# Attention: the probabilities' product with the reciprocal sum in an accumulating form, and the new keys' part on GpSimd

**Profile.** The page is one execution under the profiler, slowest core; times in us unless marked ns, Lnnn a source line. Parts: engine busy times, 40 slices in busy tenths (PEclk is TensorE's granted clock), DMA queues, the critical chain, the costliest instruction groups (busy, mean ns, idle before and its releaser), DMA issues. The chain is left out here.

```text
span 2776.6 us, 56685 instructions
## 1 busy us (share of the span) xinstructions
PE 2513.6 (91%) x16162; PEld 2177.5 (78%) x16162; DVE 1894.9 (68%) x4176; ACT 1593.2 (57%) x4495; POOL 1446.8 (52%) x1236
## 2 busy tenths in 40 slices
PE   6999999999988888888888888888888888999998
PEld 4555877877876888888888888888888886777776
DVE  6434555555512899999999999999999996232221
ACT  2224666666633777777777777777777775222221
POOL 6402777776721666666666666666666660101011
PEclk9999999999998999999999999999999999999999
DMA  3211333333343677777777777777777774323230
GB/s 114 80 57 57 96 97 107 94 94 110 94 148 116 237 250 253 258 253 253 241 245 252 250 258 259 242 240 249 253 259 252 257 272 173 112 78 111 78 110 22
DMA packets 366640, 484.72 MB, mean 175 GB/s; under 512 B 35552, under 2 KB 274400, under 8 KB 363888
## 3 DMA queue, kind: packets, MB, share of 16 engines
q1 hardware_dynamic: 310768, 315.59, 34.2%
q0 software_dynamic: 37376, 134.76, 14.2%
q10 hardware_dynamic: 18432, 33.56, 3.1%
HBM read 391.50 MB, written 92.27 MB: 174 GB/s over the span
## 5 line engine op out<-in xcount | busy, mean ns | idle before, releaser
L1049 POOL TENSOR_TENSOR klo<-kst,khi 128x544 fp32r<-128x544 f32 x512 | 688.3, 1345 | 377.8 <-ACT khi L1162 375.4
L1169 ACT ACTIVATE p_sb<-p_sb,negm 128x544 f32<-128x544 f32 x512 | 381.3, 745 | 336.7 <-DVE negm L1257 317.2
L1118 PE MATMUL psO<-pT,vst 128*128 128x128 f32 x4096 | 542.4, 276 | 0.0
L1118 PEld LDWEIGHTS psO<-pT,vst 128*128 128x128 f32 x4096 | 499.2, 192 | 0.0
L1103 PE MATMUL psTp<-ident,p_sb 128*128 128x128 f32 x2048 | 317.8, 278 | 165.4 <-DVE pn_sb L1274 165.4
L1269 DVE TENSOR_SCALAR p_sb<-p_sb,rtot 128x512 f32<-128x512 f32 x512 | 420.7, 822 | 18.2
L1103 PEld LDWEIGHTS psTp<-ident,p_sb 128*128 128x128 f32 x2048 | 233.0, 141 | 198.3 <-DVE pn_sb L1274 193.0
L1257 DVE CUSTOM_DVE_ANT_0 p_sb<-psS,mask 128x544 f32<-128x544 f32 x512 | 364.0, 711 | 0.9 <-PE psS L50 0.6
L48 PE MATMUL psS<-khi,qhi 128*128 128x272 f32 x1024 | 340.5, 333 | 16.2 <-POOL klo L1049 16.1
L1162 ACT ACTIVATE khi<-kst 128x544 fp32r<-128x544 f32 x512 | 330.6, 646 | 1.5 <-DMA kst<-kTn_dram 1.5
L48 PE MATMUL psP<-whi,xThi 128*128 128x512 f32 x768 | 315.7, 411 | 12.5 <-ACT stage L833 8.8
(11 more groups left out here) (186 smaller groups left out, 4827.8 us busy)
## 6 DMA issues: line engine op xcount, KB each, us to landing
kst<-kT_dram SPq DMA_DIRECT2D x1024, 128.0 KB
qT_dram<-stage SPq DMA_DIRECT2D x128, 256.0 KB, 2.3
qst<-qT_dram SPq DMA_DIRECT2D x64, 512.0 KB, 6.2
oT_dram<-oT ACTq DMA_DIRECT2D x128, 256.0 KB, 5.0
raw<-oT_dram SPq DMA_DIRECT2D x32, 1024.0 KB, 6.1
wraw<-wqkv_dram SPq DMA_DIRECT2D x12, 1024.0 KB, 5.0
kTn_dram<-stage SPq DMA_DIRECT2D x32, 256.0 KB, 2.3
vn_dram<-stage SPq DMA_DIRECT2D x32, 256.0 KB, 2.0
```

Of the source, the lines that this page charges most:

```text
L1049: nc.gpsimd.tensor_tensor(klo[:, h, :].rearrange("p (k n) -> p k n", n=PSIZE), kst[i][:, :, h, :], khi[:, h, :].rearrange("p (k n) -> p k ...
L1118: mm = pe.matmul(out[:, l % G4, :], vst[i][:, c, h * HD:(h + 1) * HD], pT[l % 4][:, c * P:(c + 1) * P], start=(l % G4 == 0 and c == 0), st ...
L1169: nc.scalar.activation(p_sb[:, h, :], p_sb[:, h, :], ACT.Exp, bias=negm[:, h:h + 1], scale=-1.0, accum_out=tot[:, h:h + 1]).then_inc(e_rea ...
```

**Timings so far.**

- median of 3 runs: 2778.72 us (2777.34 to 2780.63)
- span of the profiled execution: 2776.6 us
- TensorE busy: 2513.6 us (91%)
- VectorE busy: 1894.9 us (68%)
- ScalarE busy: 1593.2 us (57%)
- GpSimd busy: 1446.8 us (52%)

**Computes.**

```python
q = _rope(_rmsnorm(q, q_norm_w), pos)
k = _rope(_rmsnorm(k, k_norm_w), pos)
kc = k_cache[block_table].reshape(bsz, L, HK, D)      # L = 512, HK = 8, D = 128
vc = v_cache[block_table].reshape(bsz, L, HK, D)
k_all = jnp.concatenate([kc, k], axis=1)
v_all = jnp.concatenate([vc, v], axis=1)
...
scores = jnp.einsum('bqhd,bkhd->bhqk', q, k_all) * SCALE
scores = jnp.where(valid[:, None, None, :], scores, -1e+30)
probs = jax.nn.softmax(scores, axis=-1)
o = jnp.einsum('bhqk,bkhd->bqhd', probs, v_all)
```

**Change tried.** The product over the 512 cached columns also adds up its output (into `p_sum`, which nothing reads). The product over the 32 new columns leaves VectorE: GpSimd does it for four heads in one instruction, with a semaphore of its own, which the transpose of the four heads' new part waits for. The wait for the next scores moves between the reciprocal and the product.

```diff
@@ gpsimd
+            def norm_new(g, l):
+
+                m, h = g * STEPS + l, l % NH
+                four = slice(h - G4 + 1, h + 1)
+                pool.wait_ge(p_ready, m + 1)
+                nc.gpsimd.tensor_tensor(pn_sb[:, four, :], p_sb[:, four, L:W],
+                                        rtot[:, four].unsqueeze(2).to_broadcast([P, G4, S]), ALU.mult)\
+                    .then_inc(pn_ready, 1)
+
             def group(g, last):
                 for l in range(STEPS):
+                    if l % G4 == 0 and (l + G4 - 1 < STEPS or not last):
+                        norm_new(g, l + G4 - 1)
                     if l + SPLIT < STEPS or not last:
                         low(g, l + SPLIT)
@@ tensor, transposes
                     pe.wait_ge(s_ready, m + 1 if last and l == STEPS - 1 else m + 3)
+                    pe.wait_ge(pn_ready, g * QUADS + l // G4 + 1)
@@ vector
-            def norm(g, l):
+            def norm(g, l, scored):
 
                 m, h = g * STEPS + l, l % NH
                 dve.wait_ge(e_ready, m + 1)
+                if not zero(m, NH):
+                    dve.wait_ge(pn_ready, (g * QUADS + l // G4) - 1)
                 nc.vector.reciprocal(rtot[:, h:h + 1], tot[:, h:h + 1]).then_inc(r_ready, 1)
+                if scored:
+                    scores_done(g, l + 2)
                 dve.wait_ge(r_ready, m + 1)
-                nc.vector.tensor_scalar(p_sb[:, h, 0:L], p_sb[:, h, 0:L], rtot[:, h:h + 1], None, ALU.mult)
-
-            def norm_new(g, l):
-
-                h = l % NH
-                nc.vector.tensor_scalar(pn_sb[:, h, :], p_sb[:, h, L:W], rtot[:, h:h + 1], None, ALU.mult)\
-                    .then_inc(p_ready, 1)
+                nc.vector.tensor_scalar(p_sb[:, h, 0:L], p_sb[:, h, 0:L], rtot[:, h:h + 1], None, ALU.mult, ALU.add,
+                                        accum_out=p_sum[:, h:h + 1]).then_inc(p_ready, 1)
@@ vector, group
-                        norm(g, l + AHEAD - 2)
-                        if ahead:
-                            scores_done(g, l + AHEAD)
-                        norm_new(g, l + AHEAD - 2)
+                        norm(g, l + AHEAD - 2, ahead)
                     if ahead:
                         least(g, l + AHEAD)
```

More of the change, by code:

```diff
@@ L915, in attention @@
         rtot = sb("rtot3", [P, NH])
+        p_sum = sb("p_sum", [P, NH])
         p_sb = sb("p_sb", [P, NH, W])
@@ L942, in attention @@
         p_ready = sem("a_p_ready")
+        pn_ready = sem("a_pn_ready")
         pT_mm = sem("a_pT_mm")
@@ L1292, in _ @@
                 if l > 1:
-                    norm(0, l - 2)
-                    norm_new(0, l - 2)
-                scores_done(0, l)
+                    norm(0, l - 2, True)
+                else:
+                    scores_done(0, l)
                 least(0, l)
```

**Predicted.** VectorE and TensorE were taken to pace each other in attention. VectorE's 320 us saving exceeds TensorE's idle time, so the gain is capped at about 165 us; four fifths, 134 us, gives 2645 us, range 2618 to 2695 us.

**After the run.** Run time went down by 3.1%.

The changed kernel takes 2692.5 us (2688.4 to 2695.3) against 2778.0 us: ratio 0.9686, 95% interval 0.9673 to 0.97. The profiled execution spans 2693.5 us. The whole gain lies in attention.

A forecast was written before the change was run, and what follows sets the result against it.

The forecast's parts named there:

- TensorE's 165.4 us of idle time ahead of the transposes: In attention, TensorE's idle time ahead of the probabilities' transposes, ended by VectorE's small product; capped the gain at about 165 us.
- the accumulating form is not held up by GpSimd: VectorE's accumulating product over 512 columns was assumed not to be held up by GpSimd, unlike the plain products.
- Its price: VectorE's accumulating product of 512 columns: about 0.67 us plus 77 ns to read the sum, in all 0.75 us.
- VectorE saves 0.63 us a head: VectorE's two products, about 1.38 us a head, become one of 0.75 us; over 512 heads this saves 320 us.
- three reasons for expecting less than the whole 165 us: VectorE stays close behind TensorE; mask and low queries still meet GpSimd; the transpose of four heads also waits for GpSimd.
- the whole allowance of about 31 us: The part of TensorE's 165 us not expected as gain, since about four fifths, 134 us, was forecast.
- The failed step: GpSimd, waiting a good part of its time, takes 128 products of about 0.32 us, 41 us, due over one head later.
- the prediction's own way to a slower kernel: GpSimd's new product behind two 1.345 us subtractions at 128 groups: TensorE waits 344 us against 165 saved, about 2960 us; slower 0.04.

**Why the prediction held its range and missed part of the gain.**

The main cause of the measured 86 us: VectorE's plain products of the probabilities waited for GpSimd's subtractions (they make the low parts of the keys), TensorE waited for VectorE ahead of its transposes, and no plain product is left in any head. TensorE's wait there went from 165.4 to 0.4 us. Shown by the form alone: with the accumulating form on both products and nothing moved to GpSimd, the kernel took 2634.0 us against 2778, and the product of 32 columns took 237 to 250 ns where its plain form, with the large product accumulating, took 234 to 2423. Shown from GpSimd's side: cutting the subtraction to 256 of its 544 columns brought 152 us where the small product was plain and 13 us where it accumulated. The form alone thus gave 144 us; the changed kernel is 58 us slower than that, and TensorE waits 97.5 us for the product that went to GpSimd.

- That TensorE's 165.4 us of idle time ahead of the transposes was the prize, and that its releaser was VectorE's small product held up by GpSimd: right, as these runs show.
- That the accumulating form is not held up by GpSimd: right. All 512 cases of the large product took 745 to 749 ns, 409 of them beside one of GpSimd's subtractions; the plain form had 485 to 1717. Its price was taken as 0.75 us, the read of the sum included; VectorE's next instruction starts 0.67 us after the product, together with that read.
- The Trainium skill, page "SBUF — State Buffer", section "Who interferes with whom", says that VectorE and GpSimd share a pair of ports, that a plain `tensor_scalar` can run in a mode that uses this pair, but not the form that also writes out its accumulator, and that whoever issues first then holds the pair for the whole instruction. The traces agree on the two forms: 237 to 250 ns against 234 to 2423 for the same 32 columns. On who goes first they differ, and the measurement decides: in the kernel before, 62 of the 64 masks began inside a gather's issue on GpSimd and ahead of GpSimd's next subtraction, and that subtraction was still done 0.29 us before them. GpSimd can be the one held up, too: with its product moved ahead of the gather, 37 of those products took 0.85 to 0.94 us instead of 0.40, and each ended 0.25 us after VectorE's low queries, a subtraction of two tensors that ran beside it.
- That VectorE saves 0.63 us a head, part by the form and part by taking an instruction away: for the two together it came out, 706.2 us of products before (420.7 and 285.5) and 382.1 after. But the parts were worth next to nothing singly. With the form on the large product alone the kernel took 2774.6 us, with the move to GpSimd alone 2769.4 us, 0.1% and 0.3%, where both together bring 3.1%. In the first the remaining plain product kept its 557 ns and VectorE's mask, an instruction of each batch, rose from 1777 to 2080; in the second the remaining plain product rose from 822 to 973. As long as a plain product stood in each head beside the full subtraction, it met GpSimd, and TensorE waited 142 to 160 us.
- Of the three reasons for expecting less than the whole 165 us, two did not come. VectorE does not stay close behind TensorE: it waits 310.3 us for the scores. Mask and low queries do not go on meeting GpSimd: untouched by the diff, they fell from 1777 to 502 ns and from 1060 to 729. The third, that the transpose of four heads now also waits for GpSimd, came and was larger than the whole allowance of about 31 us.
- The size: 134 us forecast, 86 measured, 2.5 us inside the upper end of the range; that it held is partly luck. The failed step is that GpSimd has time for the new product because its result is due over one head later. In nearly all groups TensorE came for it 1.05 to 1.3 us after VectorE's last product, about half of the 2.58 us of a head. GpSimd does have idle time, but its queue is in order: at every second group of four heads the product stood behind a subtraction and a gather, and TensorE waited 97.5 us in 63 places. The product itself took 0.41 us instead of 0.32. Putting it ahead of the gather gave back about 34 us (2658.8 us) and halved the wait to 44.5. This is close to the prediction's own way to a slower kernel, at half of the groups and 1.55 us in the mean, behind a subtraction and a gather, instead of all 128 and 2.69 us behind two subtractions. It lowered the gain without undoing it.

What is left open: what shifted the mask and the low queries to better moments; how the 58 us that the changed kernel lacks against the form alone divide between the move to GpSimd and VectorE's earlier wait for the scores; and how much of the rest is the keys' transfer (ScalarE waits 107.8 us for it in the kernel with the product ahead of the gather, 66.1 in the changed one). No run took these apart.

**What to carry to other kernels.**

Where VectorE and GpSimd run side by side, look at min, median and max of one instruction: 234 to 2423 ns for 32 columns is a wait, not work. Such waits don't add up instruction by instruction: taking away one of two brought nothing, as the next plain one took over the wait, so change all of them that stand ahead of the critical engine before judging the idea. The accumulating form does it here at a fixed price: 746 ns instead of an undisturbed 485 for 512 columns, 243 instead of some 230 for 32. And before moving a small result to an engine with idle time, read what stands ahead of it in that engine's queue when it falls due: the kernel with the move was about 2% slower than the one with the form alone, and TensorE waited 97.5 us for the moved product.

**What the runs showed that was not expected.**

- A plain VectorE instruction that starts inside a gather's issue on GpSimd can wait for the subtraction behind it as well. In the kernel with the form on the large product alone, the mask at 1501.33 us, with the gather running until 1501.83 and the subtraction until 1503.20, took 2.17 us where the shortest takes 0.48; 60 of its 64 masks were such cases.
- Shortening GpSimd's subtraction from about 1.35 to 0.74 us, by leaving low parts of the keys out, was worth as much as taking the plain product out of its way: 152 us against 141, both from the kernel with the form on the large product alone. With the subtraction shortened, the form of the small product no longer mattered: 2622.7 us plain and 2621.4 accumulating. In these two kernels, the fastest of all, the mask still took 1.19 and 1.15 us in the mean: what had gone was TensorE's wait for VectorE's products, 0.4 us and none.
